# A decoder layer pair with a routed expert layer: GpSimd fetches the cards of the sure expert tiles, two tiles at a time, where SyncE fetched all 40

## The edit

GpSimd, not SyncE, fetches the cards of the 40 sure tiles. VectorE writes one more small array in the plan, `card_row`, with the card rows of every sure tile (start row plus partition). GpSimd issues one indirect DMA of 128 cards for each tile, in 20 chunks of two; a chunk first waits for the chunk before it. Chunks 0 and 1 stand ahead of the row gathers of tiles 0 and 2, chunk 2 ahead of tile 4, and one more chunk between the row gather and the scatter of each of the tiles 0 to 16. A row gather waits for its own chunk, not for all 40 tiles. SyncE goes from the plan straight on to the weights; ScalarE and the late scatter no longer wait for the cards. The `DRAIN` strings of four engines are changed with it.

```diff
+        card_row = at_home("card_row", [P, N_SURE], I32)
...
+        CHUNK = 2
...
             def other_weights():
-                sp.wait_ge(plan_step, PLAN_SURE)
-                sp.wait_ge(carded, 16 * N_CARDS[0])
-                load_cards(0)
                 for e in range(E // 2):
                     announce(e)
...
+            def sure_at(j):
+                return j if j < N_FIRST else j - (NJ - N_OUT) + N_FIRST
+
+            def sure_cards(c):
+                if c:
+                    pool.wait_ge(cards_in[0], 16 * CHUNK * c)
+                for k in range(CHUNK * c, CHUNK * (c + 1)):
+                    j = k if k < N_FIRST else k - N_FIRST + NJ - N_OUT
+                    pool.indirect_dma_start(cards[:, j, :], None, cards_dram[:, :],
+                                            bass.IndirectOffsetOnAxis(ap=card_row[:, k:k + 1], axis=0)).then_inc(cards_in[0], 16)
...
             def gather(j, q):
                 if j < N_FIRST or j >= NJ - N_OUT:
-                    pool.wait_ge(cards_in[0], 16 * N_SURE)
+                    pool.wait_ge(cards_in[0], 16 * CHUNK * (sure_at(j) // CHUNK + 1))
...
             def late():
-                pool.wait_ge(cards_in[0], 16 * N_SURE)
                 yield from scatter_cards(1)
 
             def tiles():
                 after(pool, tC1, "rows_out", GROUPS[0][1], 0)
                 after(pool, tC1, "stored", GROUPS[0][1], 0)
+                pool.wait_ge(carded, 16 * N_CARDS[0])
+                pool.wait_ge(plan_step, PLAN_SURE)
                 for j in range(4):
+                    if j % CHUNK == 0:
+                        sure_cards(j // CHUNK)
+                        yield
                     gather(j, j % 2)
                     yield
+                sure_cards(2)
+                yield
                 for j in range(N_DRAIN):
                     gather(j + 4, j % 2)
                     yield
+                    if (j + 3) * CHUNK < N_SURE:
+                        sure_cards(j + 3)
+                        yield
                     scatter(j, j % 2)
                     yield
...
             for j in range(N_DRAIN, NJ):
                 if j + 4 < NJ:
                     gather(j + 4, j % 2)
+                if (j + 3) * CHUNK < N_SURE:
+                    sure_cards(j + 3)
                 scatter(j, j % 2)
...
             def tiles():        # ScalarE
-                act.wait_ge(cards_in[0], 16 * N_SURE)
                 rows_sb(0, 0)
...
                 if sure:        # VectorE, make_plan
+                    dve.tensor_scalar(card_row[:, :], f[:, 1, 0:N_SURE], table("row"), None, ALU.add)
...
-    "Pool": "dxdxdxxxxxxxdxxxxxxxxxxxxxxxxxxxxxppppppppxx",
+    "Pool": "dxddxxxxxxxxxxxxxxdxxxxxxxxxxxxxxxxxxxxxxxxxxxxxppppppppxxx",
...
```

More of the change, by code:

```diff
@@ L488, in first_weights, with load_late_cards @@
                     load_weights(e)
[L490 to L496, removed]
+            def load_late_cards():
+                with sp.Fori(N_FIRST, NJ - N_OUT) as j:
+                    row = sp.value_load(plan[0:1, 1, bass.ds(j, 1)], min_val=0, max_val=E * CAP)
+                    sp.dma_start(cards[:, bass.ds(j, 1)].rearrange("p o c -> p (o c)"), cards_dram[bass.ds(row, P), :]) \
+                      .then_inc(cards_in[1], 16)
             def other_weights():
-                sp.wait_ge(plan_step, PLAN_SURE)
-                sp.wait_ge(carded, 16 * N_CARDS[0])
-                load_cards(0)
                 for e in range(E // 2):
@@ L519, in last_cards @@
                 sp.wait_ge(padded, 16 * (E + 1))
-                load_cards(1)
+                load_late_cards()
             def none():
@@ L1875 @@
     "SP": "dd",
-    "Pool": "dxdxdxxxxxxxdxxxxxxxxxxxxxxxxxxxxxppppppppxx",
-    "ScalarE": "dddxxddxxxddxxxxdxxdxxxxxdxdxpxxxxxxxxxxxxxxxxxxxxxxxxxxxxxxxxxxxxxx",
-    "TensorE": "dddxdxdxdxdxxdxdxxdxxdxdxxdxxdxxxxxdxdxxxxxxxxxxxxxxxxxxxxxxxxxxxxxxxxxxxxxxxxxxxxxxxxp",
-    "VectorE": "ddddddddxxddddxxddxxddxdddxxxdpppppppppppppxxpppppppppxxxxxxxxxxxxxxxxpppppppppppppppppppppppppppppp"
+    "Pool": "dxddxxxxxxxxxxxxdxxxxxxxxxxxxxxxxxxxxxxxxxxxxxxxxxppppppppxxx",
+    "ScalarE": "dddxddxxxddxxxdxxdxxxxdxxdxxpxxxxxxxxxxxxxxxxxxxxxxxxxxxxxxxxxxxxxxx",
+    "TensorE": "ddddxdxdxdxdxxdxdxxdxxdxdxxdxxxxxdxxdxxxxxxxxxxxxxxxxxxxxxxxxxxxxxxxxxxxxxxxxxxxxxxxxxp",
+    "VectorE": "ddddddddxddxddxxddxddxdddxxdxppxppppppppppppxxppppppppxxxxxxxxxxxxxxxxpppppppppppppppppppppppppppppp"
                "p",
```

## What the kernel has to compute

```python
logits = einsum('bsh,eh->bse', x, router_w)            # 8 experts
weights, indices = top_k(softmax(logits), 2)
weights = weights / (weights.sum(-1, keepdims=True) + 1e-06)
h13 = einsum('bsh,ehi->bsei', x, w13)                  # 256 -> 2 * 512
gate, up = split(h13, 2)
y = einsum('bsei,eih->bseh', silu(gate) * up, w2)      # 512 -> 256
y_sel = take_along_axis(y, indices[..., None], 2)
out = (y_sel * weights[..., None]).sum(2)              # only the two chosen experts
x = x + out
```

## Where the time went without the edit

| | |
|---|---|
| time, median of 3 runs | 1828.04 us (1817.7 to 1831.29) |
| time of the profiled execution | 1818.67 us |
| span in its profile | 1816.9 us |
| TensorE, matmul busy | 1576.3 us (87%) |
| VectorE, ScalarE, GpSimd busy | 951.5, 775.8, 613.2 us |
| granted TensorE clock, mean of the span | 0.935 |

### Its profile

How to read it: one execution, slowest core, us unless ns; L and a number is a source line. 1 busy time by engine, 2 the same in 40 slices (tenths; PEclk the granted TensorE clock), 3 DMA queues, 4 the chain that set the end, 5 groups by cost and what they waited for, 6 DMA issues and landing times. The chain is left out here.

```text
span 1816.9 us, 31142 instructions
## 1 busy us (share of the span) xinstructions
PE 1576.3 (87%) x9786; PEld 1184.4 (65%) x9787; DVE 951.5 (52%) x2137; ACT 775.8 (43%) x1771; POOL 613.2 (34%) x894
## 2 busy tenths in 40 slices
PE   6688899999999999999999997867069889999995
PEld 5566687787787787787787885745046556565653
DVE  1245776776776776777777776653023312222221
ACT  3235356456466466466465463313023223333331
POOL 2112313313323323323224223284024544444442
PEclk9779999999999999999999998767579899999998
DMA  6311011111111111111111114010042142222224
GB/s 209 76 17 22 14 28 26 25 26 25 24 25 25 26 20 28 28 20 26 30 14 30 31 17 158 5 12 16 1 160 53 27 44 44 43 44 44 43 44 112
DMA packets 206602, 75.48 MB, mean 42 GB/s; under 512 B 170884, under 2 KB 201204, under 8 KB 204756
## 3 DMA queue, kind: packets, MB, share of 16 engines
q1 hardware_dynamic: 185920, 51.05, 12.5%
q0 software_dynamic: 15680, 18.69, 6.5%
q10 hardware_dynamic: 4948, 5.05, 0.8%
HBM read 47.56 MB, written 31.35 MB: 43 GB/s over the span
## 5 line engine op out<-in xcount | busy, mean ns | idle before, releaser
L1311 PE MATMUL ps<-w_experts,hT 128*128 x568 | 263.7, 606 | 4.2 <-issue 2.3
L606 POOL TENSOR_TENSOR s_C<-s_C,small_C 128x616 f32<-128x616 f32 x64 | 77.9, 1218 | 400.2 <-DVE small_C L1531 400.1
L1814 DVE SCALAR_TENSOR_TENSOR th<-th,ps 128x512 f32<-128x512 f32 x71 | 48.8, 688 | 291.5 <-ACT th L902 291.3
L1311 PEld LDWEIGHTS ps<-w_experts,hT 128*128 128x128 f32 x568 | 103.8, 193 | 113.2 <-issue 113.1
L790 ACT ACTIVATE s_C<-s_C 128x512 f32<-128x512 f32 x128 | 81.7, 638 | 158.2 <-POOL s_C L606 108.3
L638 POOL DMA_INDIRECT hin<-rows,cards x71 | 70.9, 999 | 222.0 <-DMA sum_scratch<-y,cards 133.2
L1332 PE MATMUL ps<-w_experts,innerT 128*128 x568 | 138.0, 387 | 8.5 <-ACT innerT L932 7.7
L1115 PEld LDWEIGHTS ps<-vmain_C,pT_C 128*128 128x128 f32 x1024 | 131.1, 199 | 18.6 <-ACT pT_C L798 9.2
L1115 PE MATMUL ps<-vmain_C,pT_C 128*128 128x34 f32 x1024 | 134.9, 278 | 6.6 <-ACT pT_C L798 6.5
L1100 PE MATMUL ps<-kbd_C,qT_C 64*128 64x308 f32 x512 | 107.7, 499 | 37.9 <-ACT qT_C L777 17.2
L1108 PE MATMUL ps<-tab,s_C 128*128 128x128 f32 x512 | 83.7, 288 | 58.2 <-ACT rest_C L791 52.9
(11 more groups left out here) (272 smaller groups left out, 3449.4 us busy)
## 6 DMA issues: line engine op xcount, KB each, us to landing
w_experts<-in_w SPq DMA_DIRECT2D x8, 1024.0 KB, 9.4
vw_A<-v_scratch SPq DMA_DIRECT2D x256, 22.0 KB, 1.8
w<-in_proj SPq DMA_DIRECT2D x4, 1024.0 KB, 8.0
x_A<-in_x SPq DMA_DIRECT2D x16, 256.0 KB, 2.7
v_scratch<-v_A SPq DMA_DIRECT2D x16, 256.0 KB, 2.2
kbd_C<-keys_of_context SPq DMA_DIRECT2D x256, 9.6 KB, 1.6
sum_scratch<-x_out_C SPq DMA_DIRECT2D x16, 256.0 KB, 2.2
rows<-h_C SPq DMA_DIRECT2D x16, 256.0 KB, 2.2
```

The source lines that it names most:

```text
L606: pool.tensor_tensor(t["s"][:, u % 2], t["s"][:, u % 2], mx.unsqueeze(2).broadcast_to([P, HH, SC]), ALU.subtract).then_inc(s["shift_p"], 1)
L1311: last = pe.matmul(gu[:, q, g], hT[:, q, k], w13(e, k, g), start=(k == 0), stop=(k == KD - 1))
```

## On the chip

Faster: a run takes 2.5% less time than it did.

The changed kernel takes 1779.90 us (median; 1777.26 to 1780.88), the kernel before 1827.05 us in the same comparison: a ratio of 0.9746, 95% interval 0.9707 to 0.9786, or 47 us less.

A forecast was written before the change was run, and what follows sets the result against it. It took the kernel to be held by the 40 card loads before the first row gather: 1828 - 53 + 10 = 1785 us, put at 1783 us for a higher clock; range 1766 to 1804 us, 8 times in 10.

The forecast's parts named there:

- The gap lies wholly on the path to the end: Before the first row gather, GpSimd's 58.65 us idle, which nothing else fills, was claimed to count fully towards the end time.
- That stretch would be 53 us shorter: Before the first row gather: waiting for two card gathers, about 5 us in all, was to take off about 53 us.
- the traffic for which the forecast allowed 4 us: At the first card gathers: the second half of the weights, loading from about 1267 us, was to cost 4 us.
- The card gathers fit into GpSimd's slack: In the first 17 tiles: 2.5 us of card gathers a tile just fit GpSimd's idle time of about 2.9 us.
- the loss of 0.2 us a tile: In the first 17 tiles: an allowance for the other 38 card gathers in GpSimd's stream, 4 us in all.
- a few us for this place: Where the late card scatter has put GpSimd behind: a few us more allowed for the card gathers.
- The strongest way to a slower end: Card gathers landing late: each of 20 chunks holds GpSimd some 4 us beyond its idle time, 80 us, for 1855 us.
- The clock: TensorE's clock may stay higher after a shorter idle stretch; this moved the forecast from 1785 to 1783 us.

## Review

### Why the prediction was right in its outcome, and where its terms were off

The main cause: in the kernel before, the first row gather of the first expert tile waited until the cards of all 40 sure tiles (those known early to be full) had landed, 58.65 us in which GpSimd stood still and TensorE was busy 6.60 of 58.8 us. After the change it waits for two tiles' cards. That the wait for all 40 is the cause, and not who fetches them, is shown by two runs. With all 40 card gathers issued by GpSimd ahead of the first row gather the ratio to the kernel before rose from 0.973 to 0.993, though the second half of the expert weights loaded early there too. With SyncE's 40 loads kept, 58.20 us long as ever, and the row gathers waiting by groups of tiles, it was 0.968. The new order of work alone gave 0.998.

**The gap lies wholly on the path to the end: right.** The median fell by 47.1 us (1827.05 to 1779.90), and the stretch from the bias add (GpSimd's last step before the wait) to the first row gather by 46.5 us (59.9 to 13.4).

**That stretch would be 53 us shorter: over-sized by 6.5 us.** The forecast put the first row gather about 5 us behind the start of the first card gathers (two issues and a landing of 1.7 us, 4.2 us by its own figures). It came 12.0 us behind (1274.19 to 1286.19), for two reasons. The first is the landing. In the view of the tile cards for 1274 to 1277 us, the first two card gathers of the changed kernel took over 6 us:

```profile
DMA to landing us min/median/max: 6.0/6.1/6.3
```

SyncE had begun to issue the second half of the expert weights at 1271.02 us, and from 1272.8 to 1286.2 us the DMA share was 1.00, where it was 0.06 in the gap of the kernel before; the median of all 40 card gathers is 2.4 us. So the second gather's cards (issued at 1275.57) were in at about 1282 us, an estimate from these rows, some 8 us behind the start. This is the traffic for which the forecast allowed 4 us among its costs, and here the size was about right; that the traffic makes the landing slow was not tested by itself. The second reason was not in the forecast and accounts for the last 4 us or so: in the new order two shifts of stage C1 (GpSimd subtracts the row maxima from the scores) stand between the card gathers and the row gather, and GpSimd waited 6.01 and 1.08 us for VectorE's maxima. The end of the second shift, not the cards, let the row gather go. The order string was in the diff, and this step of the forecast did not read it.

**No term for the new order: missed, about 5 us.** With the new order alone, SyncE still loading all 40, the kernel took 1812.97 us against 1818.94. From the first to the last row gather it then takes 442.1 us where it took 447.0. The shifts that lengthen the first wait are done when the tiles begin, where before they ran between the first row gathers. That this is the cause is argued only: 2.6 us are gained by the row gather of tile 8, the rest later, and the orders of three other engines changed too.

**The card gathers fit into GpSimd's slack: right in the settled tiles; the loss of 0.2 us a tile that was allowed for them did not come.** From the row gather of tile 8 to that of tile 16 it takes 46.5 or 46.6 us, 5.82 us a tile, in the kernel before, in both traces of the changed kernel and in those of the three test kernels. GpSimd's idle time there is down from about 2.9 us a tile to about 1.1 us, in pieces of 0.3 us or less.

The loss came at two other places. From the first row gather to that of tile 8 the changed kernel takes 51.2 and 52.0 us, against 49.9 us with all 40 card gathers ahead and 50.3 us with SyncE's loads in groups: 1 to 2 us. From tile 16 to tile 24 it takes 73.2 and 70.3 us, against 66.4 to 67.6 us in the four kernels that have no card gathers there: 3 to 7 us. In this stretch GpSimd issues the 16 DMAs of the late card scatter (the cards of the last four batches), and 10 of the 40 card gathers still stand between its row gathers. The forecast had allowed a few us for this place. From tile 24 on all six run alike, 276.3 to 277.3 us. Which wait costs the time in the two places was not taken apart.

The waits of the changed kernel for card gathers, in the view of the tile cards:

```profile
  DMA cards<-sorted_cards,card_row: 1.9, 2
...
DMA to landing us min/median/max: 2.3/3.0/9.9
```

Only two waits, 1.9 us in all (the landing times are those of all DMAs with this tile). The strongest way to a slower end, chunks that hold GpSimd up for 80 us, did not come about.

**The clock: allowed 2 us, size not known.** In the 19.2 us behind the first row gather the granted clock was 0.73 where it was 0.68, so it was higher, as the forecast guessed; no run shows what this is worth.

**The sum.** Forecast: 53 us less 10 us, 43 us, and 2 us for the clock. Measured on the rows: 46.5 us from the gap, about 5 us from the order, 4 to 7 us back for the card gathers. From the bias add to the end the two profiled executions differ by 45.9 us (551.0 and 505.1 us), beside 47.1 us by the medians. The forecast of 1783 us was 3 us off the 1779.9 us because an over-sized gain and over-sized costs mostly cancelled, not because each term was right. That closeness is luck.

**The spans differ by 39.0 us, not 47.** The profiled execution of the changed kernel reached the bias add 6.9 us later than that of the kernel before (1272.76 and 1265.87 us). The profiled execution of the kernel before was one of its faster ones, 1818.67 us against a median of 1827.05 us, and that of the changed kernel stood at its median. In another profiled execution of the same changed kernel the bias add came at 1267.09 us, so most of the 6.9 us is no effect of the change. Whether a part is stays open: in the four traces of kernels that write `card_row` it came at 1266.31 us or later, in the two of kernels without it at 1261.66 and 1265.87 us. One span of each kernel is compared best from a common point behind such a difference.

On the transfers, the Trainium skill ("DMA: Bandwidth & Descriptors", section "Issuing engine by pattern") gives simple loads to SyncE and indirect ones to GpSimd, and calls SyncE's way generally the faster. A sure tile's cards lie in consecutive rows, so both are open here. SyncE's card loads of the kernel before landed in 1.7 us and the changed kernel's card gathers in 2.4 us (median in its list of DMA issues), which agrees. In issuing it was the other way round: 40 loads with a start row read for each took SyncE 58.16 us, 40 card gathers in a row GpSimd about 50.

The same page, section "Why a DMA increments its semaphore by 16 and not by 1", warns that with two DMAs in flight on one semaphore a count can be reached before the earlier one has fully landed. This is a reason for each chunk to wait for the chunk before it, and for one semaphore to each group; no run here shows it.

### What to carry to other kernels

When a loop's first step waits for a whole batch of small loads, let each step wait for its own part: here the change was worth 47 us, and with SyncE's loads kept, waited for in groups, the gain was there as well. Before moving such loads to another engine, weigh them against that engine's slack in every stage, also in the one where it is already behind; and read the order of its queue for what else now stands between the load and its first user. A row's idle time names the end of the wait, so take the gain from one common point to the first use, not from span to span.

### What the runs showed of the hardware that was not expected

The granted TensorE clock in the same stretch of time differs from one execution of a program to the next. The windows from 1220 to 1250 us of two executions of the changed kernel (us, busy time of TensorE's matmuls and weight loads, VectorE, ScalarE and GpSimd, clock, DMA share, GB/s):

```profile
1220.00:1250.00 30.00, 22.12 (x113) 17.47 (x114) 17.57 (x35) 11.66 (x30) 22.42 (x22) 0.70 0.03 2
```

```profile
1220.00:1250.00 30.00, 21.89 (x132) 15.75 (x131) 18.96 (x38) 13.30 (x33) 23.32 (x23) 0.83 0.03 2
```

With 0.70 the bias add came at 1272.76 us, with 0.83 at 1267.09 us. The kernel before had 0.89 there and 1265.87 us. That the clock alone makes these differences is not shown: the kernel with SyncE's loads in groups had 0.66 there and its bias add at 1269.06 us.

In the long gap of the kernel before the clock fell to 0.50. In the changed kernel's short one it was 0.50 too, with TensorE busy 8.96 of 13.4 us, and behind the first row gather it rose from there in both: to a mean of 0.84 over 39.6 us in the kernel before and of 0.87 in the changed one.

```profile
1272.80:1286.20 13.40, 8.96 (x25) 5.14 (x25) 3.19 (x4) 2.37 (x6) 5.69 (x6) 0.50 1.00 407
1286.20:1325.80 39.60, 37.09 (x161) 24.38 (x161) 12.28 (x26) 14.42 (x34) 20.05 (x25) 0.87 0.21 54
```

```profile
1325.80:1365.40 39.60, 33.18 (x147) 21.84 (x148) 10.61 (x21) 13.27 (x31) 11.97 (x12) 0.84 0.50 182
```

So a gap four times as long left the clock no lower, and the first 39.6 us behind it differ by only 0.03.
